# Gates applied per tile by ScalarE in a mixture-of-experts stage, results added from SBUF, and one scatter per unit issued earlier

### What is the reference?

```python
x = x + layernorm(attn(layernorm(x), ...))
x = x + layernorm(ffn(layernorm(x), gate, W1, b1, W2, b2))

def ffn(x, gate, W1, b1, W2, b2):                  # 8 experts, 256 -> 512 -> 256
    raw_gate = softmax(einsum('btd,de->bte', x, gate))
    topk_scores, topk_idx = top_k(raw_gate, 2)
    mask = one_hot(topk_idx, 8).sum(axis=-2)
    gate_topk = mask * raw_gate
    gate_topk = gate_topk / maximum(gate_topk.sum(-1), 1e-12)
    h = relu(einsum('btd,edh->beth', x, W1) + b1)
    expert_out = einsum('beth,ehd->betd', h, W2) + b2
    return einsum('bte,betd->btd', gate_topk, expert_out)
```

### What was edited?

Each scattered row carries a third extra number, the second logit less the largest. In the mixture ScalarE takes the exponential of it for each tile, GpSimd makes the gate of each row from it, and ScalarE multiplies the results with the gate after VectorE has added the bias. VectorE numbers a tile's rows one step of its loop earlier, ahead of the hidden layer's low parts. The gates over all tokens, made at the end of the attention stage before, are gone. The last stage adds the two halves in SBUF, with no weighing and no PSUM. In the attention stage the fourth of a unit's four scatters is issued one step later, in front of the weighted values of that step.

```diff
-    RW = D + 2
+    RW = D + 3
...
-        moe_banks = [psT, psA, psB, psC]
-        moe_of = lambda k, m: moe_banks[k % 4][m // 2][:, (m % 2) * D:(m % 2 + 1) * D]
+        moe_of = lambda t: yp[:, 0, ds(t * D, D)]
...
             def load_rows(j, k):
                 need(sp, s_xgp, j - 3)
+                need(sp, s_ge, j - 3)
                 need(sp, s_xid, j - 3)
...
+            def gate_exp(j, k):
+                act.wait_ge(s_xg[k], 4 * (j - k) + 16)
+                need(act, s_gt, j - 3)
+                nc.scalar.activation(gexp[:, k, :], xg[:, k, :, D + 2], ACT.Exp).then_inc(s_ge, 1)
+
+            def scale_out(j, k):
+                act.wait_ge(s_gt, j + 1)
+                act.wait_ge(s_ya, j + 1)
+                for b in range(BLOCKS):
+                    mv = nc.scalar.activation(ysb[:, k, b, :], ysb[:, k, b, :], ACT.Identity,
+                                              scale=gate_t[:, k, b:b + 1])
+                mv.then_inc(s_ys, 1)
...
-            run_steps(act, TILES, [(0, tile_weights_high), (0, first_tile), (0, rows_high), (1, hidden_parts)], 4)
+            run_steps(act, TILES, [(0, tile_weights_high), (0, first_tile), (0, rows_high), (0, gate_exp), (1, hidden_parts), (3, scale_out)], 4)
...
-            def weigh(q, k):
-                act.wait_ge(s_yp[k], 32)
-                need(act, s_nrm, q - 3)
-                if q == 0:
-                    act.wait_ge(s_ys, TILES)
-                for m in range(M):
-                    t = q * M + m
-                    nc.scalar.activation(moe_of(k, m), yp[:, 0, ds(t * D, D)],
-                                         ACT.Identity, scale=gates[:, 0, ds(t, 1)]).then_inc(s_o1, 1)
-
-            run_steps(act, NT // M, [(0, weigh), (2, norm4)], 8)
+            run_steps(act, NT // M, [(0, norm4)], 8)
...
             def number(j, k):
...
+                need(v, s_gt, j - 3)
+                nc.vector.tensor_tensor(isfirst[:, :], w, each(mark[:, ds(j, 1)]),
+                                        ALU.is_equal).then_inc(s_xoff, 1)
...
+                v.wait_ge(s_ge, j + 1)
+                nc.vector.tensor_tensor(gtop[:, k, :], gexp[:, k, :], isfirst[:, :],
+                                        ALU.max).then_inc(s_gm, 1)
                 apart(v, (s_xoff, 3 * j + 3),
                       (s_yst[k], 4 * BLOCKS * (j - k)))
-                nc.vector.tensor_tensor(xid[:, k, :], xoff[:, 2, :], xg[:, k, :, D],
-                                        ALU.add).then_inc(s_xid, 1)
+                nc.vector.scalar_tensor_tensor(xid[:, k, :], xoff[:, 1, :], float(N), xg[:, k, :, D],
+                                               ALU.add, ALU.add).then_inc(s_xid, 1)
...
             def copy_out(j, k):
...
-                                        ALU.add).then_inc(s_ys, 1)
-
-            run_steps(v, TILES, [(0, tile_weights_low), (0, rows_low), (0, first_tile), (1, hidden_low), (3, copy_out), (1, number), (1, weights)],
+                                        ALU.add).then_inc(s_ya, 1)
+
+            run_steps(v, TILES, [(0, tile_weights_low), (0, rows_low), (0, number), (0, first_tile), (1, hidden_low), (3, copy_out)],
                       4, 4)
...
             def combine(q, k):
                 b = k % 2
+                v.wait_ge(s_yp[k], 32)
+                nc.vector.tensor_tensor(yp[:, 0, ds(q * M * D, M * D)], yp[:, 0, ds(q * M * D, M * D)],
+                                        yp[:, 1, ds(q * M * D, M * D)], ALU.add).then_inc(s_o2, 1)
...
                 for m in range(M):
-                    v.wait_ge(s_o1, q * M + m // 2 * 2 + 2)
-                    nc.vector.scalar_tensor_tensor(
-                        moe_of(k, m), yp[:, 1, ds((q * M + m) * D, D)],
-                        gates[:, 1, ds(q * M + m, 1)], moe_of(k, m),
-                        ALU.mult, ALU.add).then_inc(s_o2, 1)
...
-            run_steps(pool, TILES, [(0, scatter_back)], 4)
+            def gate_weights(j, k):
+                apart(pool, (s_ge, j + 1), (s_ys, j - 3))
+                den, inv = (gpart[:, n, :] for n in range(2))
+                nc.gpsimd.tensor_scalar(den, gexp[:, k, :], 1.0, None, ALU.add).then_inc(s_gs, 1)
+                pool.wait_ge(s_gs, 2 * j + 1)
+                nc.gpsimd.tensor_tensor(inv, den, minus.to_broadcast([P, BLOCKS]), ALU.pow) \
+                  .then_inc(s_gs, 1)
+                pool.wait_ge(s_gs, 2 * j + 2)
+                pool.wait_ge(s_gm, j + 1)
+                nc.gpsimd.tensor_tensor(gate_t[:, k, :], gtop[:, k, :], inv, ALU.mult).then_inc(s_gt, 1)
+
+            run_steps(pool, TILES, [(0, gate_weights), (2, scatter_back)], 4)
...
             def outp(j, k):
-                apart(pe, (s_ys, j - 1),
+                apart(pe, (s_ya, j - 1),
                       (s_hTh, 2 * j + 2))
...
             pool.wait_ge(s_cn, 15)
-            run_steps(pool, NU, [(6, weigh_exp), (8, rstd3), (6, values), (7, rstd2),
-                                 (10, scatter)], 4, NU)
-            send(NU - 1, (NU // 2 + 1) % 2, 1)
+            run_steps(pool, NU, [(6, weigh_exp), (8, rstd3), (11, scatter(range(G - 1, G))),
+                                 (6, values), (7, rstd2), (10, scatter(range(G - 1)))], 4, NU)
+            send(NU - 1, (NU // 2 + 1) % 2, 1, range(G))
...
-                    largest, second = gmax[:, 0, steps], gmax[:, 1, steps]
+                    largest, second = gmax[:, steps], Q[:, steps, D + 2]
...
-            V_.tensor_tensor(le, le, gmax[:, 0, :].rearrange("p (t o) -> p t o", o=1)
-                             .to_broadcast([P, NT, E]), ALU.subtract).then_inc(s_glow, 1)
-            v.wait_ge(s_gexp, 2)
-            jop(V_.tensor_reduce(gz, le, AX.X, ALU.add))
...
-            act.wait_ge(s_glow, 1)
-            nc.scalar.activation(lgt[:, :, :], lgt[:, :, :], ACT.Exp).then_inc(s_gexp, 1)
-            nc.scalar.activation(gw[:, 3, :], gmax[:, 0, :], ACT.Exp, scale=0.0)
-            nc.scalar.activation(gw[:, 4, :], gmax[:, 1, :], ACT.Exp).then_inc(s_gexp, 1)
```

More of the change, by code:

```diff
@@ L124, in build @@
         posn = con[:, 3 * P + 2:3 * P + 3]
-        gates = sb(top, "gates", [P, TOPK, NT])
         mark = sb(top, "mark", [P, TILES])
@@ L246, in build @@
         lgt = sb(ctx, "lgt", [P, NT, E])
-        gmax = sb(ctx, "gmax", [P, 2, NT])
+        gmax = sb(ctx, "gmax", [P, NT])
         gl = sb(ctx, "gl", [P, G, E])
@@ L263, in build @@
         jobs = carve(1, 3, TILES).bitcast(I32)
-        gw = carve(P, 5, NT)
         cnt = carve(P, 6, E)
@@ L271, in build @@
         xid = K[:, at - 4 * BLOCKS:at].bitcast(I32).rearrange("p (k b) -> p k b", b=BLOCKS)
+        spare_k = lambda n, k: K[:, at - n:at - n + k * BLOCKS].rearrange("p (k b) -> p k b", b=BLOCKS)
+        gexp, gtop, gate_t, gpart = spare_k(16, 4), spare_k(24, 4), spare_k(32, 4), spare_k(36, 2)
+        isfirst = K[:, at - 38:at - 36]
         jf = carve(P, 3, TILES)
@@ L275, in build @@
         prior = con[:, P * 2:P * 2 + E]
-        (s_glow, s_gexp, s_g, s_gmask, s_gcnt, s_slots, s_first) = (sem(n) for n in (
-            "gate_lowered", "gate_exp", "gate_step", "gate_masks", "pairs_counted", "slots_ready",
+        (s_g, s_gmask, s_gcnt, s_slots, s_first) = (sem(n) for n in (
+            "gate_step", "gate_masks", "pairs_counted", "slots_ready",
             "first_experts_kept"))
@@ L303, in build @@
         M = 4
-        moe_banks = [psT, psA, psB, psC]
-        moe_of = lambda k, m: moe_banks[k % 4][m // 2][:, (m % 2) * D:(m % 2 + 1) * D]
+        moe_of = lambda t: yp[:, 0, ds(t * D, D)]
         s_yp = [sem(f"results_loaded{n}") for n in range(8)]
-        (s_o1, s_o2, s_st4, s_mv4, s_ve4, s_rs4, s_neg4, s_nm4, s_nrm, s_fin) = (sem(n) for n in (
-            "first_weighed", "results_added", "ln4_stats", "ln4_moments", "ln4_var_eps",
+        (s_o2, s_st4, s_mv4, s_ve4, s_rs4, s_neg4, s_nm4, s_nrm, s_fin) = (sem(n) for n in (
+            "results_added", "ln4_stats", "ln4_moments", "ln4_var_eps",
             "ln4_rstd", "ln4_neg_mean", "ln4_shift", "ln4_normed", "final_ready"))
@@ L328, in build @@
         b2all = sb(ctx, "b2all", [P, E, D])
-        xoff = sb(ctx, "xoff", [P, 3, BLOCKS])
+        s_ya = sem("tile_bias_added")
+        xoff = sb(ctx, "xoff", [P, 2, BLOCKS])
+        s_gm = sem("tile_gate_numerators")
+        s_ge, s_gs, s_gt = sem("tile_gate_exp"), sem("tile_gate_step"), sem("tile_gates")
         xgh = sb(ctx, "xgh", [P, 2, KC, TM], F32R)
@@ L475, in norm4 @@
                 for m in range(M):
-                    mv = nc.scalar.activation(nrm[:, k % 2, m * D:(m + 1) * D], moe_of(k, m),
+                    mv = nc.scalar.activation(nrm[:, k % 2, m * D:(m + 1) * D], moe_of(q * M + m),
                                               ACT.Identity, bias=nm4[:, k % 2, m:m + 1],
@@ L498, in finish_unit, with stage4_dve @@
                                ALU.add).then_inc(s_fin, 1)
-        def stage4_dve(v, weights_of, last_w2_low):
+        def stage4_dve(v, last_w2_low):
             def first_tile(j, k):
```

(60 more changed lines are left out.)

### What did one profiled run look like?

How to read it: one execution, slowest core, us unless ns; L and a number is a source line. 1 busy time by engine, 2 the same in 40 slices (tenths; PEclk the granted TensorE clock), 3 DMA queues, 4 the chain that set the end, 5 groups by cost and what they waited for, 6 DMA issues and landing times.

```text
span 655.4 us, 13500 instructions
## 1 busy us (share of the span) xinstructions
PE 519.8 (79%) x3792; PEld 487.5 (74%) x3793; DVE 467.4 (71%) x1055; ACT 331.2 (51%) x637; POOL 342.0 (52%) x370
## 2 busy tenths in 40 slices
PE   7996999999989866767510999999999999997000
PEld 2775889999888756666410999999999999997000
DVE  6559788888888888884455677766766766774493
ACT  1563344444444322222311867767767767773394
POOL 2204556578878787878672033433433433434285
PEclk9897999999999978877755899999999999999555
DMA  9336101111122122211257223323323323311793
GB/s 316 54 66 170 33 32 34 33 49 66 65 61 66 61 65 63 65 59 57 74 158 199 64 65 99 95 67 96 94 66 96 95 66 96 95 54 62 285 360 141
DMA packets 38907, 63.02 MB, mean 96 GB/s; under 512 B 9389, under 2 KB 27696, under 8 KB 38224
## 3 DMA queue, kind: packets, MB, share of 16 engines
q1 hardware_dynamic: 30240, 42.23, 21.6%
q0 software_dynamic: 6816, 18.69, 8.5%
q10 hardware_dynamic: 1808, 1.58, 1.0%
HBM read 34.12 MB, written 26.83 MB: 93 GB/s over the span
## 4 chain that ended last, share of the span: by engine, by line
PE 52%; POOL 22%; issue 13%; DVE 6%; DMA 4%; ACT 2%; SPq 0%; POOLq 0%; DVEq 0%; ACTq 0%
POOL wval L711 8%; POOL rows_in L849 8%; PE psC L686 6%; PE psC L691 6%; PE psC L687 6%; PE psC L1434 5%; PE psA L1407 5%; PE psA L668 3%; PE psA L670 3%; PE psA L669 3%; PE psB L670 3%; PE psB L668 3%; PE psB L669 3%; PE psT L637 3%; PE psC L1407 2%
## 5 line engine op out<-in xcount | busy, mean ns | idle before, releaser
L596 POOL DMA_INDIRECT rows_back<-ysb,K x78 | 92.9, 1191 | 165.6 <-DVE K L540 149.0
L1434 PE MATMUL psC<-con,wval 128*128 128x128 f32 x896 | 114.0, 289 | 30.9 <-POOL wval L711 30.9
L1434 PEld LDWEIGHTS psC<-con,wval 128*128 128x128 f32 x896 | 110.8, 205 | 33.8 <-issue 33.8
L711 POOL TENSOR_TENSOR wval<-fw,V 128x1792 f32<-128x1792 f32 x32 | 103.2, 3246 | 25.6 <-DVE fw L1035 24.1
L686 PE MATMUL psC<-w2l,hTh 128*128 x312 | 77.3, 281 | 0.9 <-issue 0.9
L687 PE MATMUL psC<-w2h,hTh 128*128 x312 | 77.1, 280 | 0.0
L849 POOL DMA_INDIRECT rows_in<-Q,slots x64 | 64.1, 1002 | 23.6 <-issue 23.3
L521 DVE TENSOR_TENSOR w1l<-w1r,w1h 128x1024 fp32r<-128x1024 f32 x39 | 47.8, 1225 | 30.6 <-issue 29.8
L983 DVE TENSOR_TENSOR prod<-psB,K 128x1792 f32<-128x1792 f32 x32 | 64.3, 2015 | 6.3 <-ACT psB L1302 5.1
L995 DVE TENSOR_REDUCE raw<-prod 128x112 f32<-128x1792 f32 x32 | 63.2, 2001 | 0.0
L686 PEld LDWEIGHTS psC<-w2l,hTh 128*128 128x128 f32 x312 | 58.8, 188 | 1.1 <-issue 1.1
(11 more groups left out here) (209 smaller groups left out, 1258.6 us busy)
## 6 DMA issues: line engine op xcount, KB each, us to landing
xg<-rows_in SPq DMA_DIRECT2D x39, 258.0 KB, 2.7
yp<-rows_back SPq DMA_DIRECT2D x16, 512.0 KB, 4.8
xs<-in_x SPq DMA_DIRECT2D x4, 1024.0 KB, 11.1
w1r<-in_w SPq DMA_DIRECT2D x8, 512.0 KB, 3.6
w2r<-in_w SPq DMA_DIRECT2D x8, 512.0 KB
out_x<-fin SPq DMA_DIRECT2D x8, 512.0 KB, 2.7
rows_in<-fill SPq DMA_DIRECT2D x11, 258.0 KB, 5.0
rows_back<-ysb,K POOLq DMA_INDIRECT x78, 2.6
```

The lines of the kernel that those rows point to most:

```text
L596: nc.gpsimd.indirect_dma_start(rows_back, bass.IndirectOffsetOnAxis(ap=xid[:, k, b:b + 1], axis=0), ysb[:, k, b, :], None).then_inc(s_yst[ ...
L711: return on.tensor_tensor(wval[:, c, lo * D:hi * D].rearrange("p (a d) -> p a d", d=DH), fw[:, c, lo * H:hi * H].rearrange("p (a o) -> p a ...
L1434: mm = nc.tensor.matmul(psW[:, (i * C + c) * P:(i * C + c + 1) * P], wval[:, c, w * D + i * P:w * D + (i + 1) * P], ident, start=(w == 0), ...
```

### How long did it take before?

| | |
|---|---|
| median of 3 runs | 658.2 us (657.67 to 659.03) |
| the profiled execution: time, span | 657.27 us, 655.4 us |
| busy: TensorE matmul, VectorE | 519.8 us (79%), 467.4 us (71%) |
| busy: ScalarE, GpSimd | 331.2 us (51%), 342.0 us (52%) |
| mean granted TensorE clock | 0.898 of full speed |
| first tile's rows turned, last tile scattered | 360.7 us, 606.4 us |

### Did it help?

New time over old: 1.092, so slower.

The changed kernel took 719.15 us (median of 4 runs, 718.67 to 719.23), against 658.29 us before: a ratio of 1.092, with a 95% interval of 1.0903 to 1.0937. It is 61 us slower. The profiled execution has a span of 717.4 us against 655.4 us.

A forecast was written before the change was run, and what follows sets the result against it. GpSimd was taken to bound the attention stage, TensorE the 39 mixture tiles, the closing chain the end. 658.2 + 67 (mixture) - 12 (attention) - 3 (end) gave 710 us, between 688 and 735.

The forecast's parts named there:

- The step that named the binding ring: Mixture tiles: scaling on ScalarE must wait for VectorE's bias addition, closing a ring of 7.8 us, or about 8.
- ScalarE's ring: Mixture tile: 6.24 - 1.02 + 1.55 standing + 0.84 for two scalings + about 0.2 exponential, 7.8 us.
- the ring through the scatter: Mixture: VectorE's row numbers, one tile earlier, wait for the scatter of four tiles before; about 7.8 us by estimate.
- The price for a tile: Mixture: 1.6 to 1.8 us more for each of 38 tiles, costing 60 to 70 us.
- The attention stage's gain: One scatter moves into GpSimd's wait for attention weights: about 1 us in each of eleven units, 1 behind, 12 us.
- The end's term: Last stage: its chain loses a pass of weighing, saving 3 us by estimate.
- The other side: Mixture: ScalarE's added work fits its waits, TensorE still sets 6.24 us a tile, 644 us; chance of faster 0.06.
- The further risk that the forecast named: Mixture: TensorE's clock may fall in the new gaps, pushing towards slower; no size given.

### Why was the prediction right in size, and where its steps were off?

The forecast was 710 us, slower, on the ground that scaling the results on ScalarE closes rings through the mixture's tiles. Measured were 719.15 us against 658.29 before. By stage it expected 67 us more in the mixture, 12 less in the attention stage and 3 less at the end; the profiles show 61.5 more, 3.45 less and 4.0 more.

**The main cause.** The mixture's tile went from 6.14 to 7.88 us, and the stage from 247.2 to 308.7 us, 61.5 us of the 62.0 by which the profiled span grew; the other stages nearly cancel. TensorE, whose granted clock is full in the mixture before and after, waits. The tile is longer because VectorE's list puts its row numbers, which wait for the scatter of four tiles before to land, in front of the low parts and the bias addition, and ScalarE's scaling, which must precede the next scatter, waits behind these. One circle is 0.79 us from the scaling to the first scatter's start, 1.37 to the second's, 2.51 to its landing, then row numbers, two low parts, the bias addition and the scaling: 7.81 us in the trace. VectorE waits 1.3 us for the landing in every tile, ScalarE 2.5 us for the bias. With only the row numbers moved behind the bias addition the kernel took 691.87 us, with only the bias addition moved ahead of the low parts 704.74 us, and with both moves 656.45 us: either ring alone still holds the tile, at 7.15 us (ScalarE's) and 7.52 us (the scatter's, less two low parts of 0.6 us each and with 0.79 us of issue more), and without both it is 6.11 us.

**The step that named the binding ring was off, and its sum counted one wait twice.** The forecast summed ScalarE's ring (last high part, low part, bias, scaling, next tile) to 7.8 us, and named the ring through the scatter second, "of about the same length by estimate". The second one binds in the changed kernel. ScalarE's own, left alone, measured 7.15 us. The forecast's sum took the whole tile of 6.24 us less the wait for TensorE, and added 1.55 us of standing for the bias addition. But the 6.24 us already held 0.57 us in which ScalarE stood at the same place, between its last high part, over at 475.33, and the next weights at 475.90. This is that high part in the kernel before:

```profile
474.71 0.62 ACT L467 CAST hTh<-K 128x512 fp32r<-128x512 f32 x1
```

Without these 0.57 us the sum is 7.2 us, close to the 7.15 measured. So ScalarE's ring by itself cost 1.0 us a tile, and 36 us of mixture in the run that had it alone. The price for a tile, 1.6 to 1.8 us over 38 tiles, was met (1.74 us) because the longer ring, which the forecast did not add up, stood where the shorter was priced too high. That part of the agreement is luck.

The 2.5 us of the landing are the largest single piece of the scatter's ring. The Trainium skill (DMA: Bandwidth & Descriptors, "Anatomy of one DMA — SWDGE (gpsimd) path") gives about 2.0 us fixed plus bytes over 436 GB/s, mostly waiting for the receipt of the write; for 128 rows of 1,024 bytes that is an estimate of 2.3 us. The trace agrees within 0.2 us in three turns of four; in the fourth the landing takes about 2.9 us.

**The attention stage's gain was oversized, 3.45 us for 12.** The step said that one scatter moved into GpSimd's wait for the attention weights saves about 1 us in each of eleven units and 1 us behind them. For the first six it is nearly right: 0.90 us a unit, 15.80 for 16.70. Then TensorE has no projections left and idles 5.35 us ahead of a unit's first window products; 28 of them take 5.72 us where they took 3.36 in the unit ahead, and the mean granted clock is 0.80 of full speed in the stretch from 230 to 264 us, after 1.00 from 197 to 230 us. The chain of waits of the changed kernel runs through these products there, so an earlier GpSimd gains nothing: a unit takes 16.76 us, against 16.62 before. Before the change the clock fell there as well, to 0.85, and the same products took 4.71 us after 6.00 us idle, but GpSimd was slow enough to be the chain still. Why the clock falls further after the change no run here shows. The gain up to there, 4.3 us at the last weighing, shrinks to 3.45 us at the first tile; in between, four of the last scatters take 1.87 to 1.96 us in place of 0.96, while VectorE subtracts 128x1024 weights with both operands in SBUF (before, only the last two were stretched, to 1.25 and 1.97). Mostly by that, the last scatter starts only 0.37 us earlier, 346.50 for 346.87. That it then lands in 5.48 us in place of 8.69 gives most of the 3.45 us back, and for that landing no run shows the reason.

**The end's term had the wrong sign, +4.0 us for -3.** The step counted the pass of weighing that leaves the chain, and not what the new addition meets. Before, VectorE added with one operand in PSUM. Now it reads both from SBUF, and beside GpSimd's 2.34 us addition of the residual its own takes 3.02 us, where it takes 1.19 us alone: its row ends 1.1 us after GpSimd's, and GpSimd's next small operation then takes 1.18 us for 0.20 and ends with VectorE's. With the addition put back into PSUM (no gates, the mixture as changed) the kernel took 711.94 us, and the end 46.85 us in place of 53.0. The statistics and the normalizing read PSUM again in that run, which by the length of their rows is at most 1.1 us of the difference. The Trainium skill says this of the pair of SBUF ports that the two engines share (SBUF — State Buffer, "SBUF: two separate sides"): an operation of VectorE with two SBUF inputs and one of GpSimd that reads SBUF exclude each other for the whole instruction. The trace agrees: 3.02 us is about 1.19 us and the 1.9 us that were left of GpSimd's 2.34.

**The other side was rightly thought unlikely, with the right condition.** The forecast said that the time falls to about 644 us if ScalarE's added work fits in its waits and TensorE still sets the tile. The work does fit; with the bias addition moved ahead of the low parts and the row numbers behind both, ScalarE even waits 0.9 us a tile for TensorE. It was the order and not the amount of work that failed. The 656.45 us measured there stand 12 us above the 644, because the attention's and the end's terms miss there too, by 8 and 7 us. The further risk that the forecast named, a fall of TensorE's clock in the mixture's new gaps, did not come: the granted clock is 1.00 there.

### What carries over to other kernels?

When work moves to another engine in a pipelined loop, follow each engine's list in order and write down every circle that passes through it, with its length by the trace; engines that are idle for a third of the time (ScalarE here) or nearly half of it (VectorE) can still set the loop. A wait for a DMA's landing belongs behind everything that the next DMA of the same circle depends on, or its buffer must be deeper (which was not tried here). Before a pass is taken out by reading SBUF twice on VectorE, look for what GpSimd does beside it.

### What did the runs show of the hardware?

In these tiles a scatter starts 0.79 us after the instruction on ScalarE that releases it (478.72 to 479.51), a piece of the circle that no row shows as work. A wait on VectorE can expose 0.79 us of issue in front of the next instruction: with the bias addition right behind the row numbers it stood there in the rows, and with two low parts between them there was no gap. And scatters from GpSimd took 1.87 to 1.96 in place of 0.96 us beside an unbroken run of seven VectorE subtractions of two float32 operands in SBUF; beside a single one in the mixture, a scatter took 1.07 us where the subtraction ended 0.2 us into it, and 1.42 to 1.47 where it ended about 0.6 us into it.
